# The first attention's opening: the queries' weights requested a block earlier, rounded parts made from PSUM, waits by tile

### What does this kernel compute?

```python
Q_RANK, KV_RANK = (192, 64)
NOPE, ROPE, VD = (128, 64, 128)
q = _rmsnorm(hidden_states @ Wq_a, q_a_ln_w) @ Wq_b
q_nope, q_pe = (q[..., :NOPE], q[..., NOPE:])
ckv = hidden_states @ Wkv_a
compressed, k_pe = (ckv[..., :KV_RANK], ckv[..., KV_RANK:])
kv = _rmsnorm(compressed, kv_a_ln_w) @ Wkv_b
q_pe = _apply_rope(q_pe, cos, sin)
k_pe = _apply_rope(k_pe, cos, sin)
scores = jnp.einsum('bhqd,bhkd->bhqk', qf, kf) * scale
```

### What was edited?

The tiles of the queries' weights, of the rounded latents and of the tables move from `mla_queries` into a new `QueryTiles`, which is allocated before `latents`. SyncE requests the weights of pairs 0, 1 and 2, the tables and the mask right behind the latents' own loads, in the block of `renorm`. In `latents` the rotations are done in two halves of four tiles, the means are taken between them, each transpose waits for its own tile, and the high and low parts of the queries' and keys' latents are made straight from PSUM, with `qT0`, `qT1` and `kT` gone. To make room, `pe0`, `pe1` and `tmp` lie in tiles that are used only later (`q32`, `q_high`, `q_low`).

```diff
+                tiles = QueryTiles(chip, parts, a, h)
...
@@ latents: loads, issued in renorm's block
         for dst, rows in ((pe0, slice(0, P)), (pe1, slice(P, Q_RANK))):
...
+        tiles.load(sp, 0)
+        tiles.tables(sp)
+        tiles.load(sp, 1)
+        tiles.load(sp, 2)
@@ latents: TensorE
-            pe.wait_ge(s_qn, NT)
-            pe.wait_ge(s_kf, NT + 2)
             pe.wait_ge(s_z, 2)
             for b in range(3):
                 for t in range(NT):
+                    pe.wait_ge(s_qn, t + 1)
+                    if b == 2:
+                        pe.wait_ge(s_kf, max(t + 3, 2 * b + t // 4 + 3))
+                    elif t % 4 == 0:
+
+                        pe.wait_ge(s_kf, 2 * b + t // 4 + 3)
@@ latents: ScalarE
-            act.wait_ge(s_rt, 4)
             for t in range(NT):
+
+                act.wait_ge(s_rt, 4 if t < 4 else 8)
                 nc.scalar.activation(qn[:, t, 0:Q_RANK], ps[:, t, 0:Q_RANK], ACT.Copy,
                                      scale=rs[:, 0, t:t + 1]).then_inc(s_qn, 1)
+            act.wait_ge(s_t, 1)
+            nc.scalar.activation(n_high[:, 0, :], q_rows(0), ACT.Copy, scale=wq[:, 0:1]).then_inc(s_nh, 1)
             act.wait_ge(s_t, 2)
-            nc.scalar.activation(qT0, ps[:, 0:2, :].rearrange("p b n -> p (b n)"), ACT.Copy, scale=wq[:, 0:1])
-            nc.scalar.activation(qT1[0:64], ps[0:64, 2:4, :].rearrange("p b n -> p (b n)"), ACT.Copy,
-                                 scale=wq[0:64, 1:2])
-            act.wait_ge(s_k, 1)
-            nc.scalar.copy(k_high[:], kT).then_inc(s_c, 1)
+            nc.scalar.activation(n_high[0:64, 1, :], q_rows(1)[0:64], ACT.Copy, scale=wq[0:64, 1:2]).then_inc(s_nh, 1)
+            act.wait_ge(s_nh, 2)
+            nc.scalar.copy(n_high[64:128, 1, :], n_high[0:64, 1, :].bitcast(F32)).then_inc(s_nh, 1)
+            act.wait_ge(s_t, 3)
+            nc.scalar.copy(k_high[:], q_rows(2)).then_inc(s_c, 1)
@@ latents: VectorE
+            dve.wait_ge(s_mm, 4)
+
+            dve.wait_ge(s_sq, 2 * 4)
+            rotations(slice(0, 4))
             dve.wait_ge(s_sq, 2 * NT)
...
+            for k, n in enumerate((Q_RANK, KV_RANK)):
+                nc.vector.tensor_scalar(ms[:, k, :], ss[:, k, :], 1.0 / n, RMS_EPS, ALU.mult, ALU.add).then_inc(s_ms, 1)
+            rotations(slice(4, NT))
+            dve.wait_ge(s_rt, 8)
...
-            dve.wait_ge(s_t, 3)
-            nc.vector.tensor_copy(kT, ps[:, 4:6, :].rearrange("p b n -> p (b n)")).then_inc(s_k, 1)
-            dve.wait_ge(s_k, 1)
-
+            dve.wait_ge(s_nh, 1)
+            nc.vector.scalar_tensor_tensor(out=n_low[:, 0, :], in0=q_rows(0), scalar=wq[:, 0:1], in1=n_high[:, 0, :],
+                                           op0=ALU.mult, op1=ALU.subtract).then_inc(s_nl, 1)
+            dve.wait_ge(s_nh, 2)
+            for i in range(2):
+                nc.vector.scalar_tensor_tensor(out=n_low[64 * i:64 * i + 64, 1, :], in0=q_rows(1)[0:64],
+                                               scalar=wq[0:64, 1:2], in1=n_high[0:64, 1, :], op0=ALU.mult,
+                                               op1=ALU.subtract).then_inc(s_nl, 1)
             dve.wait_ge(s_c, 1)
-            nc.vector.tensor_tensor(k_low[:], kT, k_high[:], ALU.subtract)
+            nc.vector.tensor_tensor(k_low[:], q_rows(2), k_high[:], ALU.subtract)
@@ new
+class QueryTiles:
+    SLOTS = 3
...
+    def load(self, sp, p):
+        s, two = p % self.SLOTS, slice(2 * p, 2 * p + 2)
+        for dst, name in ((self.wqn, "wqnT"), (self.wk, "wkT"), (self.wv, "wvT"), (self.woh, "wo")):
+            sp.dma_start(dst[:, s], self.a["l0a_" + name][two].rearrange("h p r -> p h r")).then_inc(self.s_ld[s], 16)
+
+    def tables(self, sp):
+        for i in range(2):
+            sp.dma_start(self.cos[64 * i:64 * i + 64, :], self.a["l0a_cosT"]).then_inc(self.s_c, 16)
+            sp.dma_start(self.sin[64 * i:64 * i + 64, :], self.a["l0a_sinT"]).then_inc(self.s_c, 16)
+        sp.dma_start(self.heads.mask16[:], self.a["l0a_mask"]).then_inc(self.s_c, 16)
@@ mla_queries: SyncE
-            load(0)
-            for i in range(2):
-                sp.dma_start(cos[64 * i:64 * i + 64, :], a["l0a_cosT"]).then_inc(s_c, 16)
-                sp.dma_start(sin[64 * i:64 * i + 64, :], a["l0a_sinT"]).then_inc(s_c, 16)
-            load(1)
-            load(2)
-            sp.dma_start(heads.mask16[:], a["l0a_mask"]).then_inc(s_c, 16)
@@ mla_queries: ScalarE
-            nc.scalar.copy(n_high[:, 0, :], qT0).then_inc(s_act, 1)
-            for i in range(2):
-                nc.scalar.copy(n_high[64 * i:64 * i + 64, 1, :], qT1[0:64, :]).then_inc(s_act, 1)
@@ mla_queries: VectorE
-            dve.wait_ge(s_act, 1)
-            nc.vector.tensor_tensor(n_low[:, 0, :], qT0, n_high[:, 0, :], ALU.subtract).then_inc(s_dve, 1)
-            dve.wait_ge(s_act, 2)
-            for i in range(2):
-                nc.vector.tensor_tensor(n_low[64 * i:64 * i + 64, 1, :], qT1[0:64, :], n_high[0:64, 1, :],
-                                        ALU.subtract).then_inc(s_dve, 1)
```

More of the change, by code:

```diff
@@ L1718, in l0_attn @@
     flat = chip.f[:].rearrange("p t d -> p (t d)")
-    qT0, qT1, kT = flat[:, 0:T], flat[:, T:2 * T], flat[:, 2 * T:3 * T]
     cext = flat[:, 3 * T:4 * T].rearrange("p (t e) -> p t e", t=NT)
@@ L1738, in l0_attn @@
                     for n in ("pe_high", "pe_low", "pe_rest"))
+                tiles = QueryTiles(chip, parts, a, h)
                 with ExitStack() as temp:
-                    latents(chip, temp, add_f, a, qT0, qT1, kT, k_high, k_low, cext, pe_high, pe_low, pe_rest)
+                    latents(chip, temp, add_f, a, k_high, k_low, cext, pe_high, pe_low, pe_rest, q32, h, tiles)
                 with ExitStack() as temp:
-                    mla_queries(chip, temp, a, qT0, qT1, pe_high, pe_low, pe_rest, q_dram, wo, q32, s_q, h, cext)
+                    mla_queries(chip, temp, a, pe_high, pe_low, pe_rest, q_dram, wo, q32, s_q, h, cext, tiles)
             with ExitStack() as temp:
@@ L1815, in _, with latents @@
                 norms.vector_end(dve)
-def latents(chip, mem, add_f, a, qT0, qT1, kT, k_high, k_low, cext, pe_high, pe_low, pe_rest):
+def latents(chip, mem, add_f, a, k_high, k_low, cext, pe_high, pe_low, pe_rest, q32, heads, tiles):
     nc, ps, yT = chip.nc, chip.ps, chip.yT
@@ L1832, in latents @@
     kf = sb("kf", [P, NT, P])
-    tmp = sb("tmp", [P, 4, NT, HALF])
-    pe0, pe1 = sb("pe_rows0", [P, MLA_HEADS * ROPE]), sb("pe_rows1", [64, MLA_HEADS * ROPE])
+    tmp = nc.alloc_sbuf_tensor_at("l0a_tmp", [P, 4, NT, HALF], F32, offset=heads.q_low_at)
+    pe0 = q32[:].rearrange("p a t -> p (a t)")
+    pe1 = nc.alloc_sbuf_tensor_at("l0a_pe_rows1", [64, MLA_HEADS * ROPE], F32, offset=heads.q_high_at)[:]
+    n_high, n_low = tiles.n_high, tiles.n_low
+    s_nh, s_nl = chip.sem("l0q_act_done"), chip.sem("l0q_dve_done")
     s_pe_in, s_pe_high = (chip.sem("l0a_" + n) for n in ("pe_loaded", "pe_high_cast"))
@@ L1839, in latents @@
                                        "turned", "k_high"))
-    s_k = chip.sem("l0a_kT")
     def loads(sp):
@@ L1850, in loads, with q_rows @@
         for dst, rows in ((pe0, slice(0, P)), (pe1, slice(P, Q_RANK))):
-            sp.dma_start(dst[:].rearrange("r (h c) -> r h c", h=MLA_HEADS),
+            sp.dma_start(dst.rearrange("r (h c) -> r h c", h=MLA_HEADS),
                          a["l0a_wqpe"][:, rows].rearrange("h r c -> r h c")).then_inc(s_pe_in, 16)
+        tiles.load(sp, 0)
+        tiles.tables(sp)
+        tiles.load(sp, 1)
+        tiles.load(sp, 2)
+    def q_rows(b):
+        return ps[:, 2 * b:2 * b + 2, :].rearrange("p b n -> p (b n)")
     renorm(chip, add_f, loads=loads)
@@ L1877, in _ @@
             act.wait_ge(s_pe_in, 32)
-            nc.scalar.copy(pe_high[:], pe0[:]).then_inc(s_pe_high, 1)
-            nc.scalar.copy(pe_rest[0:64, :], pe1[:]).then_inc(s_pe_high, 1)
+            nc.scalar.copy(pe_high[:], pe0).then_inc(s_pe_high, 1)
+            nc.scalar.copy(pe_rest[0:64, :], pe1).then_inc(s_pe_high, 1)
             for t in range(NT):
@@ L1912, in _, with rotations @@
             dve.wait_ge(s_pe_high, 1)
-            nc.vector.tensor_tensor(pe_low[:], pe0[:], pe_high[:], ALU.subtract)
+            nc.vector.tensor_tensor(pe_low[:], pe0, pe_high[:], ALU.subtract)
             dve.wait_ge(s_pe_high, 2)
-            nc.vector.tensor_tensor(pe_rest[64:128, :], pe1[:], pe_rest[0:64, :], ALU.subtract)
-            dve.wait_ge(s_mm, NT)
-            dve.wait_ge(s_sq, 2 * NT)
[L1920 to L1924, removed]
+            nc.vector.tensor_tensor(pe_rest[64:128, :], pe1, pe_rest[0:64, :], ALU.subtract)
+            def rotations(ts):
+                ra = ps[:, ts, Q_RANK + KV_RANK:Q_RANK + KV_RANK + HALF]
+                rb = ps[:, ts, Q_RANK + KV_RANK + HALF:NW]
+                for k, (x, y) in enumerate(((ra, cos), (rb, sin), (ra, sin), (rb, cos))):
+                    nc.vector.tensor_tensor(tmp[:, k, ts], x, y[:, ts], ALU.mult).then_inc(s_rt, 1)
```

(38 more changed lines are left out.)

### Where does the old version spend its time?

The page is one execution under the profiler, slowest core; times in us unless marked ns, Lnnn a source line. Parts: engine busy times, 40 slices in busy tenths (PEclk is TensorE's granted clock), DMA queues, the critical chain, the costliest instruction groups (busy, mean ns, idle before and its releaser), DMA issues. The chain is left out here.

```text
span 2449.8 us, 34913 instructions
## 1 busy us (share of the span) xinstructions
PE 2207.0 (90%) x12768; PEld 1290.9 (53%) x12768; DVE 1495.8 (61%) x2176; ACT 1276.5 (52%) x2133; POOL 596.0 (24%) x496
## 2 busy tenths in 40 slices
PE   5797999999999799999999959799999999999877
PEld 4565777777777575444444334234444444444443
DVE  2575777777777434579999754359999821113253
ACT  4464667776777421248888842038888842100321
POOL 1464666666666301130000013000000000001210
PEclk9898999999999899989999979899999999999888
DMA  2782111111111321140010010601121030000010
GB/s 77 235 251 65 53 57 55 56 56 52 59 53 48 111 78 45 55 107 21 21 40 21 2 69 22 167 26 27 27 45 36 2 139 20 0 0 0 0 31 35
DMA packets 82920, 138.72 MB, mean 57 GB/s; under 512 B 31201, under 2 KB 41185, under 8 KB 82802
## 3 DMA queue, kind: packets, MB, share of 16 engines
q1 hardware_dynamic: 82802, 137.11, 19.1%
HBM read 95.65 MB, written 41.03 MB: 56 GB/s over the span
## 5 line engine op out<-in xcount | busy, mean ns | idle before, releaser
L2379 POOL TENSOR_TENSOR l0a_p_low<-yT,l0a_p_high 128x1024 fp32r<-128x1024 f32 (+7 forms) x256 | 389.1, 1538 | 237.7 <-ACT l0a_p_high L2403 236.0
L198 POOL TENSOR_TENSOR applied<-prepared,neghalf 128x2 f32<-128x2 f32 x64 | 50.6, 791 | 1384.3 <-DVE prepared L160 1384.3
L1656 DVE TENSOR_REDUCE l2a_mx<-ps 128x2 f32<-128x1024 f32 x256 | 310.4, 1224 | 56.2 <-PE ps L1470 55.5
L1656 DVE TENSOR_REDUCE l1a_mx<-ps 128x2 f32<-128x1024 f32 x256 | 310.0, 1224 | 38.4 <-PE ps L1470 37.6
L1611 ACT ACTIVATE l1a_prob<-ps 128x512 f32<-128x512 f32 x512 | 278.3, 596 | 66.5 <-PE ps L1489 47.8
L1611 ACT ACTIVATE l2a_prob<-ps 128x512 f32<-128x512 f32 x512 | 278.3, 596 | 62.9 <-PE ps L1489 43.0
L2441 DVE TENSOR_REDUCE l0a_mx<-ps 128x1 f32<-128x512 f32 (+3 forms) x384 | 206.3, 551 | 76.2 <-PE ps L2284 55.2
L2456 DVE TENSOR_TENSOR yT<-ps,l0a_mrows 128x1024 f32<-128x1024 f32 (+7 forms) x256 | 192.9, 754 | 88.5 <-PE ps L2308 80.8
L2397 ACT ACTIVATE yT<-yT 128x1024 f32<-128x1024 f32 (+7 forms) x256 | 175.1, 684 | 116.9 <-DVE yT L2456 116.9
L2403 ACT CAST l0a_p_high<-yT 128x1024 fp32r<-128x1024 f32 (+7 forms) x256 | 172.5, 674 | 14.3
L2284 PE MATMUL ps<-l0a_k_high,l0a_q_high 128*128 128x512 f32 (+3 forms) x384 | 143.0, 387 | 35.3 <-DVE l0a_mx L2441 23.7
(11 more groups left out here) (306 smaller groups left out, 3929.7 us busy)
## 6 DMA issues: line engine op xcount, KB each, us to landing
l0a_q<-l0a_q SPq DMA_DIRECT2D x32, 512.0 KB, 3.3
l0q_woh<-in_l0a_wo SPq DMA_DIRECT2D x16, 512.0 KB, 4.9
l0a_q<-f SPq DMA_DIRECT2D x32, 256.0 KB, 4.7
l0a_q<-l0q_q_pe SPq DMA_DIRECT2D x32, 256.0 KB, 3.7
l0a_recip_rows<-l0a_recip_row SPq DMA_DIRECT2D x32, 256.0 KB, 3.4
l0a_o<-l0a_o_pair SPq DMA_DIRECT2D x16, 512.0 KB, 2.8
yT<-l0a_o SPq DMA_DIRECT2D x16, 512.0 KB, 3.3
l2a_k<-l2a_k_parts SPq DMA_DIRECT2D x16, 256.0 KB, 4.4
```

Of the source, the lines that this page charges most:

```text
L1656: nc.vector.tensor_reduce(mx[:, u % 2, :, p, t, c], banks(("pair", m)), AX.X, ALU.max).then_inc(s_red, 1)
L2379: nc.gpsimd.tensor_tensor(p_low[:, j % 4, P * j:T], prob[:, j % 4, P * j:T], p_high[:, j % 4, P * j:T], ALU.subtract).then_inc(s_pl, 1)
```

### What were the times without the change?

| what | value |
|---|---|
| time, median of three | 2464.71 us (2463.24 to 2464.78) |
| profiled execution's own time | 2451.58 us, span 2449.8 us |
| TensorE busy | 2207.0 us, 90% of the span |
| VectorE, ScalarE, GpSimd busy | 61%, 52%, 24% |
| opening: `renorm` | to about 27.5 us |
| opening: `latents` | 27.5 to 62.4 us |
| opening: first pairs of `mla_queries` | from 62.6 us |
| TensorE's granted clock (1.00 is 2.4 GHz), 24 to 32 us | 1.00 |
| the same, 50 to 54 us, and 62 to 78 us | 0.50 |
| the same, 78 to 82 us | 0.97 |

### What did the forecast say?

Stages closed by all-engine barriers, the first attention bound by latency: gains of 8.4, 3.4 and 2 us (13.8), less 5.5 and 1.3 us, net 7 us, giving 2457.5 us, 8 times in 10 between 2452 and 2463.

### Faster or slower?

Run time stayed within half a per cent, down by 0.47%.

The changed kernel is faster: 2452.90 us, the median of nine runs (2441.34 to 2463.37), against 2467.04 us for nine of the kernel before. The ratio is 0.9953, with a 95% interval of 0.9931 to 0.9975. That is 11.6 us (0.0047 of 2467.04), and by the interval 6.2 to 17.0 us. The two medians lie 14.1 us apart, which is inside that interval.

A forecast was written before the change was run, and what follows sets the result against it.

The forecast's parts named there:

- The wait for weights goes: Start of the queries' block: its first product no longer waits for weights until 71.05 but starts about 62.6, saving 8.4 us.
- The latents' block becomes shorter: Inside the latents' block: earlier scale factors, transposes by tile and rounded parts straight from PSUM end it 3.4 us sooner.
- the pairs gain about 2 us: Queries' pairs: VectorE's first rotation starts about 2.7 us earlier; say 2 us of it reaches stores and next loads.
- SyncE's 17 requests hold up the first barrier: Barrier before the latents' block: issuing 17 more transfers lasts until 32, so the block opens about 5.5 us late.
- TensorE idles before the latents' products and starts them at half clock: Opening of the latents' block: TensorE idles before it and starts at half clock, costing 1.3 us more.
- 13.8 less 6.8: First 83 us: gains of 13.8 us together, less the late opening of 5.5 us and slow start of 1.3 us.
- The way to a loss: First block: a full queue holds SyncE until near 41, returning all 13.8 us; the slow clock brings 2466 us.

### Why was the prediction right, and which of its terms were off?

The forecast was 2457.5 us, a gain of 7 us, 8 times in 10 between 2452 and 2463, with faster at 0.73. Measured were 2452.9 us, just inside, and a gain of 11.6 us (6.2 to 17.0). The direction held; the gain was undersized, mostly because a cost was put too high.

The first projection is the first product that needs both the queries' weights and the rounded latents. The main cause is that two things which both stood in front of it were taken away together: the queries' weights, for which TensorE had waited 8.4 us behind a barrier, and the latents' arithmetic in front of that barrier, 3.8 us, along with the splitting of the latents into high and low parts, which had lain hidden behind the wait. The first projection moved from 73.11 to 63.96 us. With the requests put back and only the arithmetic changed it stood at 68.56; with the requests early and the arithmetic as before, at 69.03. Neither half alone gives the 9.15 us. Counted from the opening of the latents' block, the way to the first projection is 45.56 us before, 40.58 with the arithmetic alone, 39.91 with the requests alone and 33.38 with both: 4.98, 5.65 and 12.18 us. Both together give 1.55 us more than the sum. With the requests alone TensorE still stood 2.71 us in front of the first projection, waiting for the splitting that the wait for weights had covered. Against that goes the wait with the arithmetic alone, which was 1.4 us shorter than before for a reason that is open.

Step by step:

- The wait for weights goes, 8.4 us. Right: in the changed kernel the block opens at 61.89 and its first product starts at 61.94, before 62.65 and 71.05. The Trainium skill, in "DMA: Bandwidth & Descriptors", section "Rules for kernel authors", says to issue a transfer early, compute, and wait on its semaphore late. This trace agrees: the wait went from 8.4 us to 0.05.
- The latents' block becomes shorter by 3.4 us. Nearly right: from opening to the next opening it took 35.10 us before and 31.31 after, 3.8 us.
- With the rotation tables there in time the pairs gain about 2 us. The size was near: from the first projection to the heads' block it took 127.24 us before and 124.17 after, 3.1 us. But 1.2 us of this are the clock's: between the first and the second pair's projections TensorE was busy throughout, 9.06 us before at a granted clock of 0.72 and 7.84 after at 0.84. The other 1.85 us are nearly all idleness of TensorE in the later pairs, 7.0 us before and 5.3 after. It was 6.2 us where late tables put the first rotation back by 1.2 us, and 4.1 to 5.4 in the four executions where the tables were in time. That points to the tables, but each is a single execution, so it is not proven. One of the four had its requests in the queries' block like the kernel before, with the mask ahead of the later weights; its idleness was 5.4 us, so the order of the requests may have been enough for this term.
- SyncE's 17 requests hold up the first barrier until 32, so the latents open 5.5 us late. The mechanism was right, the size was off. SyncE was through at 30.13. The latents opened 3.03 us late, of which the barrier held 2.06; the other 0.97 was in the first block also without the early requests. With the requests moved behind the barrier TensorE's wait there fell to 0.30 us. The last two requests stood 2.01 and 1.67 us instead of 0.47, with transfers outstanding, and the seventeen took 13.4 us together, close to the 13.8 from 18.16 to 32 of the forecast. But the two long requests ahead of them took 4.56 us here instead of 6.09, so the first of the new ones began at 16.75 and not at 18.16. The block also opened 0.45 us after SyncE was through, where the forecast's 5.5 us allow it 1.05.
- TensorE idles before the latents' products and starts them at half clock, 1.3 us. This step was wrong: it cost nothing. The 64 products took 17.46 us, against 17.47 before, at a granted clock of 1.00, after 2.36 us of idleness.

At the opening of the heads' block the terms are 8.4 and 3.8 and 3.1, less 3.0, and give the 12.2 us seen there (200.35 to 188.13). The forecast had 13.8 less 6.8. That the opening's gain reaches the end is seen in TensorE's idle time from the heads' opening to the end of the span. It is 191.4 us before, and 190.7 with the arithmetic alone, 189.2 with the requests alone, 191.1 with both, and 191.3 with both and the requests behind the barrier: what is saved in the opening does not come back as a wait. These four opened the heads' block 5.7, 9.9, 12.2 and 14.4 us early, and their ratios make 5.7, 6.9, 11.6 and 15.2 us. The order is the same, but the intervals are wide, some 5 to 9 us to either side, and by their medians alone the first two change places (4.4 and 1.6 us), so the times do not prove it pair by pair.

The way to a loss, in which a full queue holds SyncE in the first block until near 41 us, was far off: it was through at 30.13.

### What carries over to other kernels?

Look at each wait for a transfer behind a barrier and ask who could have issued it earlier; then ask what work had been hidden behind that wait, because it becomes the next one, and the two are worth most together. A request placed before a barrier cost here the 2.06 us by which its issuing engine reached the barrier last, not its transfer: read the issuing engine's last line against the compute engines' last. Put the requests behind the barrier if the block that follows is long enough: here the transfers fitted beside 17.46 us of products, and the kernel went from 0.9953 to 0.9938 of the time before, a step in the direction of the 2 us seen at the barrier but inside both intervals. The two ratios were also taken against different executions of the kernel before.

### What did the runs show of the hardware?

- Of the seventeen requests issued by SyncE in one row, fourteen held it for 0.47 to 0.71 us each and three for 1.49, 1.67 and 2.01 us, with earlier transfers outstanding. The same request of 512 KB took 0.47 us early in the row and 1.67 at its end. The Trainium skill, in "Perfetto Trace Analysis", section "DMA Instruction — HWDGE (DVE, Sync)", says that the reported span of such an instruction is the lock wait, the generation of descriptors and the sequencer's last increments, not the movement of the data. The trace agrees: in the kernel before, three requests of 512 KB in the queries' block took 9.1 us in the median from issue to landing, while two of them held SyncE for 0.47 us. What makes the late ones stand longer was not tested.
- TensorE's granted clock after three stops in the changed kernel: it was 1.00 in the products after 2.36 us of idleness. It was 0.99 through the 4.9 us of idleness before the transposes and 0.50 from 53 to 56 us, in the transposes themselves. And it fell from 1.00 to 0.50 within the 4.46 us of idleness before the queries' block (0.50 from 60 us on), where it stayed until 66. It came back sooner than in the kernel before: 0.94 between 66 and 70 us, some 4.4 us after its first product, where before it was still 0.50 between 74 and 78 us, after a start at 71.05. These are the windows of the changed kernel:

```profile
48.05:52.90 4.85, 0.00 (x0) 0.00 (x0) 2.16 (x10) 1.53 (x7) 2.90 (x1) 0.99 0.00 0
53.00:56.00 3.00, 3.00 (x14) 2.54 (x15) 2.17 (x8) 2.43 (x7) 0.00 (x0) 0.50 0.01 3
60.00:61.94 1.94, 0.01 (x1) 0.04 (x1) 1.59 (x2) 0.00 (x0) 0.05 (x1) 0.50 0.00 0
62.00:66.00 4.00, 4.00 (x13) 3.15 (x14) 0.58 (x2) 0.42 (x2) 0.00 (x0) 0.50 0.00 0
66.00:70.00 4.00, 4.00 (x19) 3.28 (x17) 2.17 (x2) 2.02 (x3) 0.09 (x1) 0.94 0.00 0
```

- Executions of one kernel on this chip differed by 0.9% among the nine of the changed kernel (2441.34 to 2463.37 us) and by 1.2% among 25 of the kernel before (2444.63 to 2472.78), and the mean granted clock went along with it (0.948 to 0.958, and 0.944 to 0.958). A change of half a per cent needed nine executions and a mark inside the kernel to be read.
